# Four of eight context pairs fetched in an earlier stage, with the cross attention's loops written out

## What was changed

Four slots hold four pairs, in buffers of layer 2 that lie unused until then; the large arrays of the layer 0 experts move into another such buffer (`home`). The eight fetches of the first four pairs are issued between the expert weights of layer 0, one behind each expert from the second on and the last behind all. Pairs 4 to 7 are fetched during the cross attention, each when its slot is free. The loops over pairs, and that of the expert fetches, are written out. GpSimd no longer copies each pair's queries; it adds the second feed-forward bias to the normed rows, and TensorE's products of ones with the bias row go. The weights of layer 2's heads, which share memory with slot 2, are fetched when the output of the seventh pair is done.

```diff
 # moe
+                        if bulk and i + s > 0:
+                            bulk.pop(0)(sp)
-                expert_pairs(sp, load)
+                if bulk:
+                    for i in range(EXPERTS // 2):
+                        load(i)
+                    while bulk:
+                        bulk.pop(0)(sp)
+                else:
+                    expert_pairs(sp, load)
 # layer_one, load_ahead
-                for n in range(2):
-                    load_features(sp, n, n)
-                    load_keys(sp, n, n)
 # cross_attention, sync
-                run_steps(sp, PAIRS, 4, 2, load)
+                for n in range(SLOTS, PAIRS):
+                    sp.wait_ge(e_ps, n - SLOTS + 1)
+                    self.load_features(sp, l2, n)
+                    sp.wait_ge(o_ps, n - SLOTS + 1)
+                    self.load_keys(sp, l2, n)
+                sp.wait_ge(o_ps, PAIRS - 1)
                 self.load_head_weights(sp, l2)
 # gpsimd
-                        g.tensor_copy(q[u][:, :], QT[:, bass.ds(n, 1), :].rearrange("p a m -> p (a m)")
-                                      ).then_inc(q_in, 1)
+                g.wait_ge(n2_ready, 1)
+                g.tensor_tensor(XR[:, :, :], XN[:, :, :], row[:, :].unsqueeze(1).to_broadcast([128, PAIRS, D]),
+                                ALU.add).then_inc(xr_in, 1)
 # tensor, and alike on the other engines
-                run_steps(pe, PAIRS, 1, 2, one)
+                for n in range(PAIRS + 1):
+                    one(n, n % 2, n)
...
-                        pe.matmul(PS[:, k, 128 * j:128 * j + 128], QT[:, 4 * k + j, :], w[:, 4, :],
-                                  start=True, stop=False)
-                        mm = pe.matmul(PS[:, k, 128 * j:128 * j + 128], self.ones[0:1, :], row[0:1, :],
-                                       start=False, stop=True)
+                        mm = pe.matmul(PS[:, k, 128 * j:128 * j + 128], QT[:, 4 * k + j, :], w[:, 4, :],
+                                       start=True, stop=True)
 # vector
+                v.wait_ge(xr_in, 1)
                 v.wait_ge(y_ps, 2)
-                chain(v.tensor_tensor(ON[:, :, :], Z, XN[:, :, :], ALU.add))
+                chain(v.tensor_tensor(ON[:, :, :], Z, XR[:, :, :], ALU.add))
 # the new fetches
+    def load_features(self, sp, b, n):
+        s = n % SLOTS
+        for par in range(2):
+            sp.dma_start(b.feats[s][par], self.t["ctxT"][2 * n + par]).then_inc(b.feat_in[s], 16)
+    def load_keys(self, sp, b, n):
+        s = n % SLOTS
+        for par in range(2):
+            keys = self.t["ctx_1024"][2 * n + par].rearrange("(c k) d -> k c d", k=CHUNK)
+            for rows in (slice(0, EVEN), slice(EVEN, CHUNK)):
+                sp.dma_start(b.keys[s][par][rows].rearrange("k (c d) -> k c d", d=D), keys[rows]
+                             ).then_inc(b.keys_in[s], 16)
 # the program
-        k.moe("l0f", False)
         with ExitStack() as whole:
             l2 = k.head_buffers(whole)
             with ExitStack() as early:
                 k.head_weights(early, l2)
+                ahead = []
+                for n in range(SLOTS):
+                    ahead.append(lambda sp, n=n: k.load_features(sp, l2, n))
+                    ahead.append(lambda sp, n=n: k.load_keys(sp, l2, n))
+                k.moe("l0f", False, ahead, l2.both)
                 k.layer_one(l2)
```

More of the change, by code:

```diff
@@ L42 @@
 PART = CHUNKS // 2
+SLOTS = 4
 QUAD = 32
@@ L409, in affine, with moe @@
                                   gb[:, k, :].unsqueeze(1).to_broadcast([128, PAIRS, D]), op))
-    def moe(self, stage, final):
+    def moe(self, stage, final, ahead=(), home=None):
         nc, t = self.nc, self.t
@@ L423, in moe @@
             w1 = [self.sb(ctx, f"w1_{s}", [128, FF]) for s in range(2)]
-            w1h, w1l = ([self.sb(ctx, f"{n}_{s}", [128, FF], F32R) for s in range(2)] for n in ("w1h", "w1l"))
-            XTh, XTl = (self.sb(ctx, n, [128, PAIRS, 128], F32R) for n in ("XTh", "XTl"))
+            if home is None:
+                home = self.sb(ctx, "home", [128, 4 * FF + 2 * PAIRS * 128], F32R)
+            w1h, w1l = ([home[:, FF * (2 * x + s):FF * (2 * x + s) + FF] for s in range(2)] for x in range(2))
+            XTh, XTl = (home[:, 4 * FF + PAIRS * 128 * x:4 * FF + PAIRS * 128 * (x + 1)].rearrange(
+                "p (t m) -> p t m", m=128) for x in range(2))
             w2 = [self.sb(ctx, f"w2_{s}", [128, FCHUNKS, D]) for s in range(2)]
@@ L471, in _ @@
                     sp.dma_start(bg[:, :], t["L0_ffn_bg"].partition_broadcast(128)).then_inc(w_in, 16)
+                bulk = list(ahead)
                 def load(i):
@@ L724, in layer_one @@
             ctx = whole.enter_context(ExitStack())
[L725 to L729, removed]
             w = self.sb(ctx, "w", [128, 5, 128])
             col = self.sb(ctx, "col", [128, 1])
-            row = self.sb(ctx, "row", [1, D])
+            row = self.sb(ctx, "row", [128, D])
             gb = self.sb(ctx, "gb", [128, 2, 2, D])
             W = self.sb(ctx, "W", [128, 3 * FFN1])
-            cT_in = [self.sem(ctx, f"cT_in{s}") for s in range(2)]
-            c_in = [self.sem(ctx, f"c_in{s}") for s in range(2)]
             w_in, ffn_in = self.sem(ctx, "w_in"), self.sem(ctx, "ffn_in")
[L739 to L746, removed]
             def load_ahead(sp):
@@ L752, in load_ahead @@
                 sp.dma_start(col[:, :], t["L1_xattn_fc1_b"].unsqueeze(1)).then_inc(w_in, 16)
-                sp.dma_start(row[:, :], t["L1_xattn_fc2_b"].unsqueeze(0)).then_inc(w_in, 16)
+                sp.dma_start(row[:, :], t["L1_xattn_fc2_b"].partition_broadcast(128)).then_inc(w_in, 16)
                 for k, src in enumerate(("ln2_g", "ln2_b", "ln3_g", "ln3_b")):
@@ L766, in layer_one, with cross_attention @@
             self.local_attention("l1s", True, load_ahead)
-            self.cross_attention(w, col, row, gb, cT, c, w_in, cT_in, c_in, load_features, load_keys,
-                                 W, WQ, ffn_in, l2)
+            self.cross_attention(w, col, row, gb, w_in, W, WQ, ffn_in, l2)
             ctx.close()
             self.quantised_ffn(WQ, l2)
-    def cross_attention(self, w, col, row, gb, cT, c, w_in, cT_in, c_in, load_features, load_keys,
-                        W, WQ, ffn_in, l2):
+    def cross_attention(self, w, col, row, gb, w_in, W, WQ, ffn_in, l2):
         nc, t = self.nc, self.t
@@ L782, in cross_attention @@
             QT = self.sb(ctx, "QT", [128, PAIRS, 128])
-            ON = self.sb(ctx, "ON", [128, PAIRS, D])
+            ON = XT
             fold = self.sb(ctx, "fold", [128, 128])
-            q = [self.sb(ctx, f"q{s}", [128, 128]) for s in range(2)]
+            XR = l2.XT
             P = l2.P
@@ L792, in cross_attention @@
             COUNT, LENGTH, TOP, BIAS, SUM, INV = range(6)
-            (fold_ps, fold_in, xt_ps, xt_in, qt_ps, qt_in, q_in, e_ps, cnt_in, len_ps, len_in,
+            (fold_ps, fold_in, xt_ps, xt_in, qt_ps, qt_in, xr_in, e_ps, cnt_in, len_ps, len_in,
              pad_in, top_in, p_in, pt_ps, pt_in, o_ps, o_in, step, ot_ps, ot_in, z_ps,
              n2_ready, h_ps, h_in, y_ps) = (self.sem(ctx, n) for n in (
-                 "fold_ps", "fold_in", "xt_ps", "xt_in", "qt_ps", "qt_in", "q_in", "e_ps", "cnt_in",
+                 "fold_ps", "fold_in", "xt_ps", "xt_in", "qt_ps", "qt_in", "xr_in", "e_ps", "cnt_in",
                  "len_ps", "len_in", "pad_in", "top_in", "p_in", "pt_ps", "pt_in", "o_ps",
@@ L820, in _ @@
                        allow_small_or_imprecise_dtypes=True).then_inc(kidx_in, 1)
[L821 to L826, removed]
-                        g.tensor_copy(q[u][:, :], QT[:, bass.ds(n, 1), :].rearrange("p a m -> p (a m)")
-                                      ).then_inc(q_in, 1)
-                run_steps(g, PAIRS, 1, 2, one)
+                g.wait_ge(w_in, 16 * 11)
+                g.wait_ge(n2_ready, 1)
+                g.tensor_tensor(XR[:, :, :], XN[:, :, :], row[:, :].unsqueeze(1).to_broadcast([128, PAIRS, D]),
+                                ALU.add).then_inc(xr_in, 1)
             @block.tensor
@@ L848, in one @@
                     if live(known, 0, PAIRS):
-                        pe.wait_ge(cT_in[u], 8 * (n - u) + 16)
-                        pe.wait_ge(q_in, n + 1)
+                        pe.wait_ge(l2.feat_in[n % SLOTS], n // SLOTS * 32 + 32)
                         for b in range(BANKS):
@@ L855, in one @@
                                 mm = pe.matmul(PS[HALF * par:HALF * par + HALF, 3 * u + b, 0:BANK_KEYS],
-                                               q[u][:, HALF * par:HALF * par + HALF],
-                                               cT[u][:, par, BANK_KEYS * b:BANK_KEYS * b + BANK_KEYS],
+                                               QT[:, n, HALF * par:HALF * par + HALF],
+                                               l2.feats[n % SLOTS][par][:, BANK_KEYS * b:BANK_KEYS * b + BANK_KEYS],
                                                start=True, stop=True)
```

(32 more changed lines are left out.)

## What the kernel has to compute

```python
# layer 0, feed-forward: 8 experts, 512 wide, gated by the two best
h = gelu(x @ W1[e] + b1[e]); x += G[:, e] * (h @ W2[e] + b2[e])

# layer 1, cross attention (eps 1e-5, DK = 8), after its self attention
energy = einsum('bqd,bkd->bqk', x @ Wq2, context @ Wk2)       # 56 x 1500 for each batch
lengths = sum(energy[:, 0] != 0, axis=-1)
energy = where(kidx >= lengths, -inf, energy)
o = einsum('bqk,bkd->bqd', softmax(energy / sqrt(DK)), context @ Wv2)
n2 = layer_norm(x + o, g2, b2)
y = layer_norm(n2 + relu(n2 @ fc1_w + fc1_b) @ fc2_w + fc2_b, g3, b3)
```

## Baseline

| | us |
|---|---|
| median of 3 runs (1751.29 to 1755.04) | 1753.84 |
| the profiled execution | 1752.74 |
| span of its profile | 1751.0 |
| TensorE busy in the span | 1501.6 (86%) |
| VectorE busy | 1248.1 (71%) |
| ScalarE busy | 838.4 (48%) |
| GpSimd busy | 329.3 (19%) |

### One profiled run, no edit

One profiled execution on the slowest core, in us unless ns is written; L12 is line 12 of the kernel. 1 busy time (PEld: TensorE's weight loads), 2 busy tenths in 40 slices (PEclk: granted clock), 3 DMA queues, 4 the chain that ended last, 5 costly groups with the idle time before them and its releaser, 6 DMA issues. The chain is left out here.

```text
span 1751.0 us, 39790 instructions
## 1 busy us (share of the span) xinstructions
PE 1501.6 (86%) x15246; PEld 1268.9 (72%) x15246; DVE 1248.1 (71%) x2541; ACT 838.4 (48%) x1257; POOL 329.3 (19%) x453
## 2 busy tenths in 40 slices
PE   3897377455899999999999999478999999996995
PEld 2897255345799999999999998235777777774895
DVE  4312653486688888888888885437888888884598
ACT  1332132142566666666666663044666666653432
POOL 0110000001333333334333330012111111100330
PEclk9899687766999999999999999788999999998898
DMA  1111689110111111111111100015654565450110
GB/s 35 49 37 33 154 218 213 30 36 1 50 48 45 37 35 35 35 35 36 57 47 36 35 0 3 4 40 135 144 120 115 126 144 118 118 109 30 45 37 22
DMA packets 93076, 115.83 MB, mean 66 GB/s; under 512 B 12337, under 2 KB 78306, under 8 KB 92962
## 3 DMA queue, kind: packets, MB, share of 16 engines
q1 hardware_dynamic: 92962, 114.19, 26.3%
HBM read 76.35 MB, written 0.46 MB: 44 GB/s over the span
## 5 line engine op out<-in xcount | busy, mean ns | idle before, releaser
L2315 DVE TENSOR_REDUCE l3att_parts<-PS 112x1 f32<-112x500 f32 x384 | 245.7, 669 | 55.5 <-PE PS L2053 48.1
L1732 ACT CAST l2att_PT<-PS 125x512 fp32r<-125x512 f32 x336 | 175.3, 595 | 221.3 <-PE PS L1671 221.3
L1772 DVE TENSOR_REDUCE l2att_neg<-PS 128x1 f32<-128x1500 f32 x112 | 192.7, 1721 | 76.8 <-PE PS L1664 76.8
L1778 DVE TENSOR_TENSOR l2att_PT<-PS,l2att_PT 125x512 fp32r<-125x512 f32 x336 | 210.2, 681 | 1.5 <-ACT l2att_PT L1732 1.5
L2180 ACT ACTIVATE l3att_P<-PS 125x1344 f32<-125x1344 f32 x128 | 165.2, 1291 | 76.9 <-PE PS L2072 76.9
L1671 PEld LDWEIGHTS PS<-all_ident,l_P 128*125 128x125 f32 x1344 | 163.5, 187 | 15.0 <-DVE l_P L1786 6.5
L1741 ACT ACTIVATE l_P<-PS,l2att_neg 128x1500 f32<-128x1500 f32 x112 | 171.0, 1526 | 3.9 <-DVE l2att_neg L1772 3.9
L1703 PE MATMUL PS<-l2att_PT,l_cc 125*128 125x256 f32 x576 | 170.5, 296 | 0.0
L1671 PE MATMUL PS<-all_ident,l_P 128*125 128x128 f32 x1344 | 165.4, 273 | 4.8 <-DVE l_P L1786 4.8
L2053 PE MATMUL PS<-l3att_KS,l3att_QB 97*112 97x500 f32 x384 | 156.6, 462 | 10.6 <-POOL l3att_QB L2240 4.1
L1705 PE MATMUL PS<-l2att_PT,l_cc 125*128 125x256 f32 x576 | 162.5, 282 | 0.0
(11 more groups left out here) (569 smaller groups left out, 2864.3 us busy)
## 6 DMA issues: line engine op xcount, KB each, us to landing
l3att_KS<-l3att_kh SPq DMA_DIRECT2D x128, 187.5 KB, 3.9
l_QP<-in_ctxT SPq DMA_DIRECT2D x8, 1500.0 KB, 12.1
l_cT<-in_ctxT SPq DMA_DIRECT2D x16, 750.0 KB
l_c<-in_ctx SPq DMA_DIRECT2D x16, 750.0 KB
l3att_cT<-in_ctxT SPq DMA_DIRECT2D x16, 750.0 KB, 4.4
l3att_KS<-l3att_kl SPq DMA_DIRECT2D x64, 187.5 KB, 4.7
l_QP<-in_ctx SPq DMA_DIRECT2D x8, 1344.0 KB
l0f_w<-in_L_ffn_W SPq DMA_DIRECT2D x16, 256.0 KB, 3.1
```

The source lines that it names most:

```text
L1732: act.copy(PT[:, 4 * g:4 * g + 4, PLACE[u1], 0, :], PS[0:CHUNK, 3 * s1 + g, :].rearrange("k (c r) -> k c r", r=128)).then_inc(hi_in, 1)
L1772: v.tensor_reduce(neg[:, s:s + 1], E, XY_AXES, ALU.max, negate=True).then_inc(top_in, 1)
L1778: v.tensor_tensor(PT[:, 4 * g:4 * g + 4, at, 1, :], PS[0:CHUNK, 3 * s1 + g, :].rearrange("k (c r) -> k c r", r=128), PT[:, 4 * g:4 * g + 4 ...
L2315: v.tensor_reduce(parts[:, u % 2, half, i:i + 1], PS[0:HROWS, PLACES[p], 0:BANK_KEYS], X_AXIS, ALU.max, negate=True).then_inc(top_in, 1)
```

## On the chip

The kernel now needs 1.4% less time.

| | before | after |
|---|---|---|
| median, us (4 runs each) | 1754.44 (1751.29 to 1755.79) | 1729.29 (1727.65 to 1733.10) |
| ratio, 95% interval | | 0.9862 [0.9841, 0.9883] |
| span of the profiled execution, us | 1751.0 | 1727.7 |

The kernel is 25 us faster; the profiled executions differ by 23.3 us. From the page of the kernel after: the span, the busy engines, and the transfers in 40 slices (slices 2 to 4 hold the experts, 6 and 7 the cross attention's loop).

The account below looks back on a forecast made before the run. The prediction took layer 1's cross attention to be bound by context transfers; 22 us from its loop and 2.1 us from the bias products made 24 us, forecasting 1730 us, range 1724 to 1738.

Parts of the forecast that it names:

- Transfers bound the loop: Layer 1's cross attention: transfers, not an engine, set the time; 3000 KB per pair at 235 GB/s take 13.1 us.
- The experts do not pay for it: Layer 0's experts: 12.3 MB moved under them, transfer share 0.09, TensorE sets the time; expert weights should not come late.
- the rival of late expert weights: Layer 0's experts: bulk fetches delay seven experts by 6.5 us each, 45 us lost, 1775 us; chance of slower 0.04.
- 22 us from the Exps of the loop: Layer 1's cross attention: the last Exp comes near 277.7 us, or 279, against 300.85, a gain of 22 us.
- nearly all steps run at 7.5 us: Layer 1's cross attention: seven steps of 7.5 us from Exp to Exp put the last Exp near 277.7 us.
- a short wait: End of the cross attention's loop: the last keys arrive near 279 us, so the last Exp comes then, not at 277.7.
- The bias: Second feed-forward product behind the loop: sixteen bias products leave the path, 2.1 us; GpSimd's addition hides behind the first product.
- Written out loops, 3 us inside the steps: Cross attention's loop: writing it out drops the loop's entry, perhaps 3 us, already inside the 22 us of the steps.

## Looking back

### Why the prediction was right in its sum, and wrong in several of its terms

The main cause of the gain is that TensorE no longer waits for context in nearly every step of layer 1's cross attention. From the first Exp (ScalarE's exponential of one pair's scores) to the addition behind the projection the kernel took 90.6 us before and 73.7 us after, 16.9 us of the 25 us. With no pair fetched under layer 0's experts, two in the self attention as before, and the rest of the change kept, it took 83.4 us and the whole kernel 1744.49 us against 1729.29 us; the Exps of late pairs stood 12.0 to 13.5 us apart again, where the change has 7.7 us. So the early fetch is worth 9.8 us by the trace and 11.8 us by the ratios to the kernel before (0.9929 - 0.9862 = 0.67%).

**Transfers bound the loop: right.** The prediction read this from steps of 7.47 us with data ready and 13.27 us without, and from 3000 KB at 235 GB/s being 13.1 us. With half of the bytes gone from the loop, five of its seven steps from Exp to Exp take 7.1 to 7.7 us. That the short step was priced well is partly luck: it was read between the first two Exps, where TensorE's products with the keys (229.72 to 234.86 us before) are still running when the second Exp starts at 232.63 us. In the later steps they lie between two Exps, and with the data there TensorE is busy 32.72 of 35 us. The Trainium skill, page "DMA: Bandwidth & Descriptors", section "Rules for kernel authors", says to issue a transfer early and wait for it late; this case's trace agrees, with 14.3 us of TensorE's waits for keys before and none after.

**The experts do not pay for it: right.** Their stage, from its first statistics to those of the next stage, took 123.2 us before and 122.9 us after, with transfers at 153 GB/s beside TensorE's 19.11 us of work in 20 us. So the rival of late expert weights, 1775 us, did not come about.

**22 us from the Exps of the loop: mis-sized, 13.1 us.** The step that failed is "nearly all steps run at 7.5 us" with at most "a short wait" at the end. Two steps do not. The second takes 10.6 us before and 10.7 us after. Its products with the keys ran 5.39 us at half the clock with the change (5.14 us before); the same 48 instructions take 2.84 us a step later. The granted clock fell from 1.00 to 0.50 between 224.5 and 225.0 us, after a stretch with gaps (from 216.0 to 223.4 us TensorE was busy 3.09 of 7.4 us), and rose near 231.5 us, after one almost without (5.95 of 6.4 us from 225.0 us). No run took this step away. The last step takes 14.1 us: TensorE waits 3.65 us for the features of pair 7, and then does their scores at half the clock too. The prediction took its wait, 279 us against 277.7 us, from the arrival of the last keys, while the last Exp hangs on the last features. Timeline of TensorE with the change:

```profile
225.95 5.39 PE L862 MATMUL PS<-l_QP,l1c_PT 125*64 125x128 f32 x48 [0.46 <-ACT l1c_PT L914]
...
236.28 2.84 PE L862 MATMUL PS<-l_QP,l1c_PT 125*64 125x128 f32 x48
...
273.57 1.09 PE L838 MATMUL PS<-l_cT,l1c_QT 128*64 128x500 f32 x1 [3.65 <-DMA l_CH<-in_ctxT]
```

And its busy us in those stretches and between them (the last three numbers are the granted clock, the transfer share and GB/s):

```profile
226.00:231.30 5.30, 5.30 (x50) 5.30 (x52) 2.61 (x4) 1.64 (x2) 0.00 (x0) 0.50 0.00 0
235.00:270.00 35.00, 32.72 (x351) 23.50 (x349) 24.34 (x41) 14.04 (x23) 0.00 (x0) 1.00 1.12 253
273.50:278.80 5.30, 5.23 (x13) 1.27 (x13) 0.00 (x0) 0.00 (x0) 0.00 (x0) 0.50 0.71 137
```

0.50 is the level of 1.2 GHz, 1.00 that of 2.4 GHz. The prediction counted a wait and not the slow products behind it. That the last step was a matter of transfers was tried: with the features of the next pair asked for ahead of the keys, so that the queue does not stand from 216.9 us to 231.4 us behind a wait for the first output, that step took 7.7 us, and from the first Exp to the addition behind the projection it was 67.2 us instead of 73.7 us. The Trainium skill, page "TensorE: Matmul & The Clock Gate", section "HAM oscillation — how this bites in real kernels", describes waits for transfers after which the products start at the lower clock each time; the trace agrees, 1.00 ahead of the wait for pair 7 and 0.50 after it.

**What lies behind the last Exp: not counted, 3.9 us.** The products of the last two pairs waited for keys too, before the change, and the prediction took only the distance between Exps.

**The bias: mis-sized, 2.1 us forecast, about 5 us measured.** The prediction took the price from a group of sixteen products in a row. The products of ones stood between those of the weights, and alternating, an instruction starts every 0.21 us, not every 0.13 us. From Relu to addition it was 8.03 us before and is 3.01 us; with the products put back alone it was 7.78 us and the kernel took 1737.94 us, 4.0 us more by the ratios, a difference that the whole times alone do not resolve. GpSimd's addition takes 2.35 us and ends long before it is wanted, as forecast.

**Written out loops, 3 us inside the steps: wrong, nothing measurable.** With the loops of the kernel before written out, and GpSimd's copy of the queries gone with them, the time was 1755.77 us against 1757.43 us, ratio 0.9991 [0.9978, 1.0003]. The prediction names no row for its 3 us. The one step of that excess is from the second Exp to the third, 10.6 us against 7.5 us; written out, it is 10.8 us, so it is not the entry of a loop.

**What the prediction did not see.** The change also asks for each pair batch by batch, six transfers instead of three. Done alone in the kernel before, this gave 0.9978 [0.9962, 0.9994], or 3.9 us, at 239 GB/s instead of 229 GB/s from 240 to 300 us.

So the forecast of 24 us met 25 us by luck, because the errors cancelled: 9 us too many between the Exps, 4 us and 3 us too few behind them, and in the two profiled executions 2.2 us of difference in the untouched stage ahead of the experts. Added up alone, the early fetch (11.8 us), the bias (4.0 us, not clear of zero), the split transfers (3.9 us) and the loops (1.6 us, not clear of zero) make 21 us of the 24 us that the ratio gives. The other 3 us are not settled: the intervals are wider than that, and the other buffers were not tried alone.

### What to carry to other kernels

When a loop is bound by transfers and an earlier stage leaves the queue idle, fetch what fits into that stage, and check that the issuing engine is done before the stage's barrier: with the same four pairs fetched in the shorter self attention the kernel took 1741.15 us (ratio 0.9897 [0.9846, 0.9947], not clear of the change), and its trace lost 12.7 us at that stage's barrier while SyncE was still issuing behind transfers at 250 GB/s. Price a wait of TensorE with the slow products that follow it. Take the price of instructions from a place with the same neighbours, not from a row of one kind.

### What the runs showed of the hardware

- The issue of keys in SyncE's queue takes longer while transfers are under way. With the change the four key transfers of pair 4, with no transfer moving from 226.0 to 231.3 us, took 4.07 us to issue, those of pair 5 9.54 us. The two feature transfers of a pair took 0.82 to 1.01 us either way. Queue of SyncE with the change:

```profile
231.38 4.07 SPq L1069 DMA_DIRECT2D l_QP<-in_ctx  x4
...
239.17 9.54 SPq L1069 DMA_DIRECT2D l_QP<-in_ctx  x4
```

- Features and keys do not move at one rate, so the 235 GB/s of the prediction is an average of two kinds of transfer. With two feature transfers alone in the queue the change moved 422 GB/s at a share of 1.02; from 245 to 252 us, with the keys of pair 5 under way, 207 GB/s at 1.18. Rows of the features are 6000 bytes long, those of the keys 512 bytes; that this is the cause was not tried. Busy us with the change (the last three numbers as above):

```profile
218.50:221.00 2.50, 2.50 (x12) 0.60 (x10) 2.26 (x3) 0.00 (x0) 0.00 (x0) 1.00 1.02 422
245.00:252.00 7.00, 6.55 (x66) 4.38 (x64) 4.49 (x10) 3.20 (x5) 0.00 (x0) 1.00 1.18 207
```

- Two 750 KB transfers for the features, and keys batch by batch in four, moved at 239 GB/s from 240 to 300 us, one of 1500 KB and two for the keys at 229 GB/s. The Trainium skill, page "DMA: Bandwidth & Descriptors", section "Rules for kernel authors", asks for at least 1 MiB in a transfer for the best bandwidth; here the smaller ones were not slower, and the measurement decides. Why they were faster is open.
- Products of ones and of weights in alternation started every 0.21 us at a granted clock of 0.96, products of weights alone every 0.13 us at 1.00. Why alternation costs so much was not tried.
